# Four quarters of TensorE at once for the maxima of the attention scores

### What is the reference?

```python
q = _rms(heads(wq), qn_w)
k = _rms(heads(wk), kn_w)
v = heads(wv)
scores = jnp.einsum('bhqd,bhkd->bhqk', q, k) * HD ** (-0.5)
scores = jnp.where(causal[None, None], scores, -jnp.inf)
attn = jax.nn.softmax(scores, axis=-1)
ao = jnp.einsum('bhqk,bhkd->bhqd', attn, v).transpose(0, 2, 1, 3).reshape(B, T, C) @ wo.T
```

### Which lines change?

A matmul of `m` uses 64 rows and 64 columns of TensorE. Before, the two heads of a pair went to two diagonal quarters, and the next pair followed on the same two. Now the odd pair's heads write to the other half of the partitions, into the bank above, so two pairs stand on four quarters. `mr` is cut otherwise: 20 units of 1,024 scores in place of 14 of 1,024 and 8 of 768. Groups 2 and 3 get two partial maxima, joined by one more small operation each (4 in all). `qT2` turns the odd pairs' queries across the halves too, into a second bank. The order is the old one for the first 50 items; the rest of it and all banks are new. The load of ScalarE's gelu table, written ahead of `act.0` before, stands near the end of the list now (`table.0`).

```diff
-        step = 2 * CH // keys
-        out += [(g, p, step, keys) for p in range(4 * quad, 4 * quad + 4, step)]
+        for part, k0 in enumerate(range(0, 2 * P * (g + 1), CH)):
+            keys = min(CH, 2 * P * (g + 1) - k0)
+            pairs = 2 * CH // keys
+            out += [(g, p, pairs, part, k0, keys) for p in range(4 * quad, 4 * quad + 4, pairs)]
...
-                    v.tensor_reduce(mx[:, g, p:p + np_], two("m", n, np_ * keys).rearrange("p (n k) -> p n k", n=np_),
+                    v.tensor_reduce(mx[:, g, p:p + pairs, part_].rearrange("p (i y) -> p y i", y=2),
+                                    two("m", n, 2 * CH).rearrange("p (y i k) -> p y i k", y=2, k=keys),
                                     AX_X, ALU.max, negate=True).then_inc(m_reduced, 1)
+                    if n in M_LAST and g >= 2:
+                        quad = p // 4
+                        dve.wait_ge(m_reduced, n + 1)
+                        first, second = (mx[:, g, 4 * quad:4 * quad + 4, c] for c in range(2))
+                        v.tensor_tensor(first, first, second, ALU.min).then_inc(m_merged, 1)
...
-                    turn_queries(bank_of(what, n), g, range(4 * quad, 4 * quad + 4)).then_inc(qT2_done, 1)
+                    for odd in range(2):
+                        last = turn_queries(ps[:, BANK[what, n] + odd, :], g, range(4 * quad + odd, 4 * quad + 4, 2), odd)
+                    last.then_inc(qT2_done, 1)
...
-                    for i in range(np_):
-                        for k0 in range(0, keys, CH):
-                            wdt = min(CH, keys - k0)
-                            at, diag = i * keys + k0, k0 + wdt == keys
-                            for rr in (half_rows(0), half_rows(1)):
-                                last = mm(both[rr, at:at + wdt], stack(g)[rr, p + i, :], kst[rr, p + i, k0:k0 + wdt], start=True, stop=not diag)
-                            for rr in (half_rows(0), half_rows(1)) if diag else ():
-                                last = mm(both[rr, at + wdt - 2 * P:at + wdt], identb[rr, rr], mask_q[rr], start=False, stop=True)
+                    diag = k0 + keys == 2 * P * (g + 1)
+                    for i in range(0, pairs, 2):
+                        quarters = [(odd, half_rows(a), ps[half_rows(a ^ odd), BANK[what, n] + odd, i // 2 * keys:(i // 2 + 1) * keys]) for odd in range(2) for a in range(2)]
+                        for odd, rr, to in quarters:
+                            last = mm(to, stack(g)[rr, p + i + odd, :], kst[rr, p + i + odd, k0:k0 + keys], start=True, stop=not diag)
+                        for _, rr, to in quarters if diag else ():
+                            last = mm(to[:, keys - 2 * P:keys], identb[rr, rr], mask_q[rr], start=False, stop=True)
...
+                elif what == "table":
+                    act.preload_act_table_set("gelu_and_others")
                 elif what == "act":
...
-                    if n == 0:
-                        act.preload_act_table_set("gelu_and_others")
```

More of the change, by code:

```diff
@@ L94, in max_units @@
     for g, quad in FOURS:
-        keys = 2 * P * (g + 1)
-        step = 2 * CH // keys
-        out += [(g, p, step, keys) for p in range(4 * quad, 4 * quad + 4, step)]
+        for part, k0 in enumerate(range(0, 2 * P * (g + 1), CH)):
+            keys = min(CH, 2 * P * (g + 1) - k0)
+            pairs = 2 * CH // keys
+            out += [(g, p, pairs, part, k0, keys) for p in range(4 * quad, 4 * quad + 4, pairs)]
     return out
@@ L169 @@
 SCHEDULE = """
[L170 to L197, removed]
@@ L198 @@
-out.4 down.6@1 out.5 down.7@7 out.6 out.7
+pads.0 idle.0@3 pads.1 pads.2 values.0 pads.3 ln.0 ln.1 fold.0@2 agg.0 ln.2 idle.1@1 root.0 ln.3 takefold.0 idle.2@4 agg.1 root.1 xn.0 xn.1 xT.0@2 fold.1@3
+xn.2 takeX.0 xn.3 ln.4 q.0@2 ln.5 ln.6 xT.1@5 ln.7 takeq.0 agg.2 takefold.1 root.2 scores.0@2 takeX.1 scores.1@6 top.0 choose.0 q.1@1 top.1 negm.0 vo.0@3
+takeq.1 choose.1 negm.1 exp.0 xn.4 exp.1 xn.5 select.0 takevo.0 xn.6 scores.2@0 xn.7 top.2 turn.0@1 nqk.0 select.1 takeT.0 xT.2@5 negm.2 scores.3@4 takeX.2
@@ new lines @@
+choose.2 exp.2 turn.1@2 top.3 q.2@6 bias.0 takeT.1 av.0@0 av.1@3 choose.3 negm.3 rden.0 select.2 takeq.2 rden.1 x1.0 x1.1 scores.4@5 exp.3 stats.0 select.3
+stats.1 top.4 turn.2@1 negm.4 z.0 choose.4 scores.5@2 zroot.0 takeT.2 top.5 av.2@4 turn.3@7 vo.1@1 exp.4 rden.2 bias.1 select.4 takeT.3 choose.5 x1.2 zc.0
+lower.0 scores.6@6 negm.5 takevo.1 exp.5 av.3@4 zT.0@0 scores.7@1 takez.0 kq.0@0 top.6 stats.2 rden.3 choose.6 x1.3 negm.6 select.5 exp.6 stats.3 turn.4@4
+top.7 negm.7 z.1 takekq.0 takeT.4 choose.7 rms.0 turn.5@6 v.0@3 select.6 zroot.1 takeT.5 av.4@0 zc.1 rden.4 exp.7 av.5@6 rden.5 rms.1 zT.1@5 takeV.0 seed.0
@@ new lines @@
+turn.6@2 x1.4 select.7 takez.1 kq.1@1 takeT.6 x1.5 stats.4 stats.5 rms.2 z.2 zroot.2 rms.3 turn.7@5 takekq.1 rms.4 takeT.7 rms.5 av.6@7 rms.6 zc.2 v.1@1 kn.0
+seed.1 rms.7 rden.6 rms.8 hi.0 rms.9 takeV.1 kn.1 zT.2@3 r1.0 mid.0 x1.6 takez.2 av.7@4 stats.6 lo.0 hi.1 kq.2@1 r1.1 moreh.0 rden.7 mid.1 more.0 idle.3@7
+moreh.1 x1.7 takekq.2 more.1 stats.7 keyT.0@0 takeK.0 keyT.1@4 takeK.1 rms.10 z.3 lo.1 qT.0@3 rms.11 keyT.2@5 zroot.3 seed.2 keyT.3@7 rms.12 takeQ.0 rms.13
+zc.3 m.0@2 rms.14 takeK.2 takeK.3 qT.1@6 zT.3@1 takeQ.1 takez.3 m.1@5 kn.2 mr.0 mr.1 hi.2 most.0 kq.3@4 takekq.3 m.2@1 r1.2 v.2@5 mid.2 v.3@0 m.3@3 mr.2
@@ new lines @@
+takeV.2 qT2.0@6 rms.15 more.2 rms.16 lo.2 m.4@1 takeV.3 moreh.2 takeQ2.0 mr.3 most.1 seed.3 rms.17 keyT.4@0 most.2 qT2.1@6 qT.2@5 takeQ.2 mr.4 keyT.5@3
+takeQ2.1 m.5@4 rms.18 rms.19 takeK.4 s2.0@6 takeK.5 m.6@2 e2.0 s2.1@0 e2.1 mr.5 mr.6 kn.3 hi.3 v2.0@7 m.7@4 s2.2@0 r1.3 e2.2 mid.3 qT2.2@2 v2.1 s2.3@0
+takeQ2.2 moreh.3 v2.2 most.3 e2.3 mr.7 m.8@2 qT2.3@0 more.3 v2.3 lo.3 qT.3@6 mr.8 takeQ2.3 takeQ.3 most.4 keyT.6@1 m.9@2 m.10@4 keyT.7@6 sums.0 takeK.6
+takeK.7 mr.9 s2.4@0 s2.5@2 e2.4 m.11@6 e2.5 s2.6@0 mr.10 mr.11 m.12@4 e2.6 v2.4@3 m.13@0 mr.12 v2.5 s2.7@6 qT2.4@4 v2.6 most.5 takeQ2.4 e2.7 m.14@4 qT2.5@6
@@ new lines @@
+back.0@2 takeQ2.5 mr.13 v2.7 mr.14 s2.8@6 sums.1 m.15@0 s2.9@3 e2.8 v2.8@7 inverse.0 mr.15 most.6 m.16@5 e2.9 heads.0 m.17@0 mr.16 s2.10@3 v2.9 back.1@2 mr.17
+s2.11@5 e2.10 m.18@3 v2.10 qT2.6@0 mr.18 inverse.1 e2.11 s2.12@5 takeQ2.6 m.19@0 s2.13@3 heads.1 v2.11 e2.12 mr.19 most.7 s2.14@5 v2.12 e2.13 y.0 aoT.0@2
+s2.15@3 s2.16@0 e2.14 takeA.0 s2.17@5 v2.13 v2.14 y.1 e2.15 v2.15 s2.18@3 e2.16 e2.17 s2.19@1 sums.2 v2.16@0 e2.18 v2.17 qT2.7@6 root.3 y.2 e2.19 s2.20@3
+takeQ2.7 proj.0@5 x2.0 s2.21@6 e2.20 s2.22@1 x2.1 e2.21 v2.18 e2.22 v2.19 root.4 s2.23@3 x2.2 s2.24@6 v2.20 v2.21 xfT.0@5 takeF.0 s2.25@1 e2.23 s2.26@3 v2.22
@@ new lines @@
+v2.23 e2.24 v2.24 s2.27@6 e2.25 gate.0@1 base.0 logits.0 e2.26 e2.27 logits.1 logits.2 logits.3 s2.28@4 s2.29@2 logits.4 v2.25 v2.26 v2.27 e2.28 e2.29 v2.28
+win.0 gtanh.0 v2.29 hb.0@1 back.2@3 sums.3 weights.0 inverse.2 heads.2 act.0 hb.1@7 back.3@5 hb.2@2 act.1 inverse.3 weights.1 act.2 hb.3@0 heads.3 hb.4@1
+aoT.1@4 hb.5@6 act.3 act.4 hb.6@3 weights.2 win.1 takeA.1 act.5 proj.1@5 weights.3 hb.7@4 silu.0 x2.3 act.6 win.2 x2.4 root.5 hb.8@7 win.3 silu.1 hb.9@0 x2.5
+win.4 hb.10@6 act.7 hb.11@1 hb.12@4 weights.4 act.8 weights.5 act.9 hb.13@3 act.10 weights.6 act.11 act.12 xfT.1@0 weights.7 takeF.1 act.13 down.0@5 weights.8
@@ new lines @@
+hb.14@2 gate.1@4 hb.15@6 glu.0 logits.5 hb.16@3 hb.17@1 base.1 act.14 logits.6 glu.1 hb.18@0 logits.7 down.1@2 logits.8 act.15 act.16 hb.19@3 hb.20@6 act.17
+logits.9 act.18 act.19 out.0 win.5 hb.21@5 win.6 gtanh.1 hb.22@7 act.20 act.21 down.2@4 weights.9 win.7 act.22 hb.23@6 down.3@1 out.1 win.8 weights.10
+weights.11 silu.2 hb.24@2 out.2 hb.25@3 weights.12 hb.26@7 weights.13 win.9 act.23 hb.27@0 hb.28@6 weights.14 act.24 weights.15 out.3 silu.3 hb.29@1 act.25
+weights.16 act.26 weights.17 glu.2 act.27 act.28 down.4@5 down.5@2 glu.3 down.6@3 act.29 out.4 out.5 table.0 down.7@4 out.6 out.7
@@ L213 @@
 ORDER, BANK = parse()
-TWO_BANKS = {"s2": 0, "m": 0, "scores": 4, "turn": 4}
+TWO_BANKS = {"s2": 0, "m": 0, "qT2": 0, "scores": 4, "turn": 4}
 def group_of(n):
@@ L314, in build @@
         vg = sb("vg", [P, NT, PAIRS, 32])
-        mx = sb("mx", [P, NG, PAIRS])
+        mx = sb("mx", [P, NG, PAIRS, 2])
         pt = sb("pt", [P, NPT, 2, 4, P])
@@ L411, in build @@
         m_reduced = sem("m_reduced")
+        m_merged = sem("m_merged")
         most_step = sem("most_step")
@@ L567, in take_queries2 @@
             eng.wait_ge(qT2_done, n + 1)
-            t5 = bank_of("qT2", n)[:, 0:4 * SLOT // 2].rearrange("p (n x) -> p n x", n=4)
-            to = stack(g)[:, 4 * quad:4 * quad + 4, :]
+            t5 = two("qT2", n, 2 * CH).rearrange("p (y c) -> p y c", y=2)[:, :, 0:SLOT]
+            to = qst[:, 4 * quad:4 * quad + 4, g].rearrange("p (i y) h x -> p y i (h x)", y=2)
             if SIDE["takeQ2"][n] == "a":
-                copy(words(to), t5).then_inc(side_signal("takeQ2", n), 1)
```

(39 more changed lines are left out.)

### What did one profiled run look like?

How to read it: one execution, slowest core, us unless ns; L and a number is a source line. 1 busy time by engine, 2 the same in 40 slices (tenths; PEclk the granted TensorE clock), 3 DMA queues, 4 the chain that set the end, 5 groups by cost and what they waited for, 6 DMA issues and landing times.

```text
span 97.1 us, 3270 instructions; the slowest of 8 cores (96.2 to 97.1 us)
## 1 busy us (share of the span) xinstructions
PE 92.2 (95%) x1266; PEld 72.0 (74%) x1266; DVE 80.8 (83%) x268; ACT 64.4 (66%) x154; POOL 30.5 (31%) x83
## 2 busy tenths in 40 slices
PE   5998999999999979999999999999999999999990
PEld 6895857669599959886885865554547779999990
DVE  6268999999999997979999999999983246896981
ACT  1515665256488997998699369257888899766640
POOL 6572463085050295482632710101013020020000
PEclk9999999999999999999999999999999999999999
DMA  2959997000000000000000000000000000000000
GB/s 39 213 123 309 279 296 280 15 0 0 5 8 0 17 7 3 7 17 0 0 0 7 0 0 7 0 0 7 0 7 0 7 0 10 0 0 7 3 27 27
DMA packets 2384, 4.19 MB, mean 43 GB/s; under 512 B 320, under 2 KB 1856, under 8 KB 2368
## 3 DMA queue, kind: packets, MB, share of 16 engines
q1 hardware_dynamic: 1936, 3.64, 13.1%
q10 hardware_dynamic: 432, 0.34, 1.5%
HBM read 3.72 MB, written 0.13 MB: 40 GB/s over the span
## 4 chain that ended last, share of the span: by engine, by line
PE 43%; DVE 27%; POOL 11%; issue 7%; ACT 5%; DMA 4%; DVEq 0%; POOLq 0%; ACTq 0%
PE ps L1319 9%; PE ps L1286 8%; DVE mx L927 7%; PE ps L1255 6%; PE ps L1271 5%; DVE m L847 4%; DMA xs<-in_x 4%; PE ps L1329 4%; DVE psel L861 3%; DVE repl L853 3%; POOL sm L604 3%; PE ps L1095 2%; PE ps L1232 2%; PE ps L1257 2%; DVE tmp L498 2%
## 5 line engine op out<-in xcount | busy, mean ns | idle before, releaser
L927 DVE TENSOR_REDUCE mx<-ps 128x1 f32<-128x768 f32 (+3 forms) x22 | 23.7, 1119 | 0.4 <-PE ps L1257 0.3
L799 ACT ACTIVATE pt<-ps 128x512 f32<-128x512 f32 (+3 forms) x30 | 19.1, 686 | 3.6 <-PE ps L1276 1.9
L1255 PE MATMUL ps<-kst,qst 64*64 64x512 bf16 (+1 forms) x96 | 13.5, 349 | 0.0
L1286 PE MATMUL ps<-pt,vg 128*32 128x128 f32 (+3 forms) x240 | 10.3, 299 | 0.0
L1186 PE MATMUL ps<-xT,qT 128*128 128x512 f32 (+3 forms) x24 | 9.2, 497 | 0.4 <-ACT qT L728 0.3
L1201 PE MATMUL ps<-vo,pselT 128*128 128x129 f32 x72 | 9.0, 277 | 0.0
L1201 PEld LDWEIGHTS ps<-vo,pselT 128*128 128x128 f32 x72 | 8.5, 191 | 0.8 <-ACT prob L741 0.6
L1271 PEld LDWEIGHTS ps<-qst,kst 64*128 64x128 bf16 x240 | 5.4, 94 | 4.6 <-issue 1.4
L741 ACT ACTIVATE prob<-ps,negm 128x128 f32<-128x128 f32 (+7 forms) x8 | 5.8, 742 | 4.2 <-DVE repl L853 3.8
L1271 PE MATMUL ps<-qst,kst 64*128 64x64 bf16 (+3 forms) x240 | 8.4, 196 | 0.2
L1257 PE MATMUL ps<-cst,identb 64*64 64x256 bf16 x64 | 8.4, 269 | 0.0
(11 more groups left out here) (174 smaller groups left out, 212.4 us busy)
## 6 DMA issues: line engine op xcount, KB each, us to landing
w<-in_wts SPq DMA_DIRECT2D x1, 1024.0 KB, 11.1
w<-in_wts SPq DMA_DIRECT2D x1, 962.0 KB, 8.3
xq<-in_xp SPq DMA_DIRECT2D x1, 640.0 KB, 5.1
xs<-in_x SPq DMA_DIRECT2D x2, 128.0 KB, 3.8
xs<-in_x SPq DMA_DIRECT2D x1, 256.0 KB, 5.5
cst<-in_place SPq DMA_DIRECT2D x1, 160.0 KB, 8.4
w<-in_wqkvo ACTq DMA_DIRECT2D x1, 132.0 KB, 3.7
w<-in_wqkvo ACTq DMA_DIRECT2D x1, 128.0 KB, 4.2
```

The costliest lines, as they stand in the source:

```text
L799: nc.scalar.activation(pt[:, n % NPT, :, :, 0:wdt], two("s2", n, 2 * CH).rearrange("p (a n q) -> p a n q", a=2, n=4)[:, :, :, 0:wdt], ACT. ...
L927: v.tensor_reduce(mx[:, g, p:p + np_], two("m", n, np_ * keys).rearrange("p (n k) -> p n k", n=np_), AX_X, ALU.max, negate=True).then_inc( ...
L1255: last = mm(both[rr, at:at + wdt], stack(g)[rr, p + i, :], kst[rr, p + i, k0:k0 + wdt], start=True, stop=not diag)
L1286: last = mm(bank[32 * i:32 * i + 32, :, at:at + half], vg[:, kb, 4 * quad + i, :], pt[:, n % NPT, :, i, 0:half], start=first, stop=final)
```

### What were the times without the change?

| | before |
|---|---|
| median of 3 runs | 98.82 us (98.78 to 98.94) |
| span of the profiled execution, slowest core | 97.1 us |
| TensorE matmul (PE) busy | 92.2 us, 95% |
| VectorE (DVE) busy | 80.8 us, 83% |
| ScalarE (ACT) busy | 64.4 us, 66% |
| GpSimd (POOL) busy | 30.5 us, 31% |
| chain that ended last | PE 43%, DVE 27%, POOL 11%, issue 7%, ACT 5%, DMA 4% |
| granted TensorE clock | 1.000 on all cores |

### What was expected?

The prediction took VectorE's reductions to bound the maxima up to 72 us and ScalarE the stretch to 80 us. Its terms, 0.5 + 0.9 = 1.4 us off, gave 97.4 us, 8 times in 10 between 95.4 and 99.2.

### What happened to the run time?

Run time went up by 1.5%.

The changed kernel takes 100.34 us (median of 4 runs, 100.28 to 100.42), the kernel before 98.85 us (98.78 to 98.94). The ratio is 1.015 with a 95% interval of 1.0135 to 1.0164: 1.5 us slower, where 1.4 us faster was forecast.

What follows compares the result with a forecast made beforehand.

Steps and rivals of the forecast that it cites:

- 0.5 us won up to the last maximum: Up to the end of the maxima near 72 us: only VectorE's idle time can be won, an estimated 0.5 us.
- the sentence on the other side: Strongest way to a slower kernel: VectorE waits, gelu load costs 1.28 us; 99.9 us. Slower by over 0.2%: chance 0.21.
- The new order: In VectorE's full stretch: the new order or banks could make VectorE wait; no size of its own.
- TensorE's saving: Matmuls and masks of the maxima, 12.3 us: half goes if four quarters run together, about 6 us of TensorE's time.
- VectorE's reductions stay: In the maxima: reductions take 24.4 us against 24.7 us before; four joins of 0.1 to 0.2 us give that back.
- Most of the 6 us becomes waiting for VectorE: Up to near 72 us: VectorE's reductions hold the end of the maxima, so most of TensorE's 6 us becomes waiting.
- The 0.9 us behind the maxima: From 72 to 80 us: TensorE ahead, ScalarE sets the pace; about 0.8 us and a little more, 0.9 in the sum.

### Why was the prediction wrong?

**The cause of the measured outcome is a second table load of ScalarE.** The diff moves the hand-written load of the gelu table from ahead of the first gelu to the end of the order, and the gate's tanh ahead of the first gelu. Without a load by hand in front of them, the tanh got a load of its own (80.70 us) and the gelu another (82.22 us), 1.28 us each and back to back on the chain, where the kernel before has one, which runs beside TensorE's matmuls and is not on the chain; the first gelu ran at 83.52 us and not at 82.17 us. With the load alone put back behind the last exponential, everything else as changed, the kernel took 99.17 us in place of 100.34 us, level with the 98.83 us of the kernel before beside it (ratio 1.0018, 0.9982 to 1.0054). With the load taken out of the kernel before and the tanh moved ahead of the first gelu, both behind the gate's logits, that kernel got two loads and became 1.1 to 3.1 us slower, 1.28 us of it the second load and 0.49 us a wait for the logits. The Trainium skill, page "ScalarE: Activation LUTs", section "Table sets: the hidden batching unit", has the rule behind it: calls are batched by set and not by function, since a function outside the active set brings a load. The trace agrees: with the gelu set loaded ahead of both, the tanh at 81.77 us and the gelu at 81.88 us needed no other.

**Where the prediction had this.** It added up 0.5 us won up to the last maximum and 0.9 us behind it. It named the load only in the sentence on the other side, as a cost "on the way to the gate or twice", and put zero for it in the sum. That is the step that failed first: the diff showed the load behind all its users, so one load more was to be looked for in the order of the activations and not left to chance. Its price, 1.28 us from the row of the kernel before, was right: it took 1.28 us again, and putting the load back gave 1.17 us.

**The new order was put at zero too.** The prediction named it as a danger, without a size. With the load put back and the odd pairs on their own two quarters again, in the new order, units and banks, the kernel took 103.72 us, 4.9 us more than the kernel before; the four quarters gave 4.55 us of that back. So the whole is 4.9 - 4.55 + 1.17 = 1.5 us. The new order was made for four quarters, and what they give in the old one was not run, so these two numbers belong together and neither is the price of its part alone.

**TensorE's saving.** Forecast about 6 us from two pairs on four quarters. The busy time of the scoring matmuls and masks fell from 21.9 to 12.4 us before against after, and back on two quarters in the new order it was 18.8 us. Right: 6.4 us by the run that changed the quarters alone; the other 3.1 us of busy time went with the new order and units, which no run takes apart. The Trainium skill, page "TensorEngine Tiling (Array Packing)", section "Key Properties", says that tiles operate independently; the trace agrees: four further matmuls of 512 columns in a row added 0.22 us to the chain on four quarters (0.56 less 0.34 us) and 0.49 us on two (1.04 less 0.55 us).

**VectorE's reductions stay.** Forecast 24.4 us and four joins of 0.1 to 0.2 us; measured 20 reductions of 1.217 us and joins of 0.164 us each. The end of the maxima was to win about 0.5 us: from the first to the last reduction it is 27.95 us in place of 28.86, 0.9 us less. Right in kind and a little small, and 0.4 us of it was lost ahead of the first reduction, which starts at 43.87 in place of 43.42 us; the part of the new order that stands ahead of it brings it later.

**"Most of the 6 us becomes waiting for VectorE."** This was too simple. With VectorE's reductions halved (10 us less work) the kernel gained only 0.4 us, and VectorE waited 6.1 us for scores. With the quarters back to two it lost 4.55 us. With an order that delayed the reductions by 0.9 us it lost 0.95 us. So in the new order VectorE's chain and TensorE's, with the exponentials between its matmuls, are nearly equally long: 6.4 us more of matmuls cost 4.55 us, 0.9 us of delay on VectorE 0.95 us, and 10 us less on VectorE gave 0.4 us. VectorE's chain ends at about 65 us; from there on TensorE's matmuls are the chain, and halving the reductions left that stretch as long as it was (14.42 us from 66 us to the table load in both). Once VectorE is relieved, the chain up to 65 us is mostly matmuls, with exponentials and copies of keys between them; none of these was shortened by itself.

**The 0.9 us behind the maxima.** This step failed. It took for granted a TensorE that is ahead when the maxima end, with ScalarE as the pace behind them. But TensorE is itself the chain there, and already was before (chain of the kernel before, then of the changed one):

```profile
64.13 0.05 issue
64.17 0.40 PE ps L1271 x8
```
```profile
64.78 0.34 DVE avs L889
65.13 0.14 issue
65.26 0.40 PE ps L1193 x8
```

From here to 79.68 us the chain of the changed kernel is TensorE's matmuls, with 0.04 us between them in all, and that of the kernel before is TensorE's without a gap. TensorE does not wait for the last reduction; it starts `s2.14`, the first scores of the stretch behind, 0.4 us before that reduction ends (71.38 against 71.82 us), and has no time to spare there to do more ahead. Both kernels have the same 16 exponentials left at that point, and from the end of the last reduction to the table load it takes 8.88 us in place of 8.58. Instead of 0.9 us won, 0.3 us was lost; which part of the new order loses it stays open. With one load the rest of the kernel still took 16.6 us where it took 16.2, and that stays open too. Together: +0.4 us to the first reduction (the median of the cores), -0.9, +0.3 and +0.4 make +0.2 us, as the spans of the profiled executions show (median of the cores 97.05 us with one load against 96.8 us).

### What carries over to other kernels?

When a reordering moves a table load or the first user of a table, list the activations in their new order and mark where the set changes; here one load in front of all its users ran beside TensorE's matmuls, and the second cost 1.17 us. When two engines are full side by side, adding work to either costs most of it, though taking it from one gives little (here 0.4 us for 10 us of VectorE); an experiment that only adds load can therefore not tell what a saving is worth. Before counting on time won in a later stretch, look up in the chain which engine sets its pace, and whether that engine gets there earlier.

### What did the runs show of the hardware?

The tanh of the gate ran from the gelu table when that was active (0.02 us after the load at 80.47 us in the kernel with one load), and got another load ahead of it when it stood first with nothing loaded by hand. Where a load by hand exists, its place matters and not only its presence: in the changed kernel it stood behind the last user and came as a third load behind the exponentials, at 94.84 us, with nothing behind it on ScalarE.

A load took 1.28 us and the next activation began 0.02 us after it. The Trainium skill, page "ScalarE: Activation LUTs", section "What ACT_TABLE_LOAD costs", gives about 1283 ns for the load, which the trace shows, and a drain of about 1380 ns with it for every switch. No such drain is in these traces: the load starts at 80.70 us, 0.02 us after the last exponential (80.30 + 0.38 us), so a switch cost about 1.3 us.

Four quarters did twice the work of two: four masks of 256 columns took 0.11 against 0.22 us, and four further matmuls of 512 columns in a row added 0.22 against 0.49 us. The first four behind other work showed less of it, 0.34 against 0.55 us of the chain, which counts from the end of that work.
